# Quantised MLP: token quantising on POOL, rounding of the gated products on ACT, residual on VectorE, maxima over partitions through TensorE

**Profile.** One profiled execution on the slowest core, in us unless ns is written; L12 is line 12 of the kernel. 1 busy time (PEld: TensorE's weight loads), 2 busy tenths in 40 slices (PEclk: granted clock), 3 DMA queues, 4 the chain that ended last, 5 costly groups with the idle time before them and its releaser, 6 DMA issues. The chain is left out here.

```text
span 1186.6 us, 22398 instructions
## 1 busy us (share of the span) xinstructions
PE 902.3 (76%) x7784; PEld 749.2 (63%) x7784; DVE 679.2 (57%) x1720; ACT 497.6 (42%) x1087; POOL 416.2 (35%) x395
## 2 busy tenths in 40 slices
PE   0793289999985244999918989999998999916676
PEld 0352267777765233888717988888898889803343
DVE  3418488888864621121225576767676676538865
ACT  0214266766742260111114545455464555336621
POOL 2007445545431564600035345343444532110033
PEclk9977599999975556999966999999999999957676
DMA  9400000000006113744200000000000000000011
GB/s 185 113 1 0 1 2 2 0 0 0 0 1 214 31 35 106 228 144 148 90 20 10 2 11 7 4 10 0 8 0 8 6 0 1 1 1 1 1 29 48
DMA packets 33078, 43.56 MB, mean 37 GB/s; under 512 B 8944, under 2 KB 27394, under 8 KB 33028
## 3 DMA queue, kind: packets, MB, share of 16 engines
q1 hardware_dynamic: 23536, 33.67, 9.7%
q0 software_dynamic: 8256, 8.34, 2.7%
q10 hardware_dynamic: 1236, 0.91, 0.3%
HBM read 34.21 MB, written 9.04 MB: 36 GB/s over the span
## 5 line engine op out<-in xcount | busy, mean ns | idle before, releaser
L1438 ACT ACTIVATE ta_o_hi<-ps 128x276 fp32r<-128x276 f32 x256 | 98.9, 404 | 166.6 <-PE ps L1365 166.5
L1382 PE MATMUL ps<-ta_o_hi,tied_w_hi 128*128 128x276 f32 x512 | 160.0, 313 | 1.1 <-DVE ta_o_lo L1583 1.1
L1583 DVE TENSOR_TENSOR ta_o_lo<-ps,ta_o_hi 128x276 fp32r<-128x276 f32 x256 | 104.9, 444 | 87.2 <-ACT ta_o_hi L1438 86.7
L1383 PE MATMUL ps<-ta_o_lo,tied_w_hi 128*128 128x276 f32 x512 | 149.2, 291 | 0.0
L1384 PE MATMUL ps<-ta_o_hi,tied_w_lo 128*128 128x276 f32 x512 | 148.8, 291 | 0.0
L1702 POOL TENSOR_TENSOR ta_e<-ta_e,ta_rc 69x552 f32<-69x552 f32 x64 | 71.0, 1110 | 161.4 <-DVE ta_rc L1569 161.1
L1382 PEld LDWEIGHTS ps<-ta_o_hi,tied_w_hi 128*128 128x128 f32 x512 | 97.7, 191 | 7.0 <-issue 3.9
L717 POOL TENSOR_TENSOR at_e<-at_e,at_rc 69x552 f32<-69x552 f32 x64 | 69.6, 1107 | 80.6 <-DVE at_rc L675 80.6
L1383 PEld LDWEIGHTS ps<-ta_o_lo,tied_w_hi 128*128 128x128 f32 x512 | 97.7, 191 | 0.0
L1384 PEld LDWEIGHTS ps<-ta_o_hi,tied_w_lo 128*128 128x128 f32 x512 | 97.4, 190 | 0.0
L1363 PE MATMUL ps<-ta_at_hi,ta_xhi 69*128 69x276 f32 x256 | 79.8, 312 | 21.2 <-DVE H L1589 9.2
(11 more groups left out here) (249 smaller groups left out, 2150.5 us busy)
## 6 DMA issues: line engine op xcount, KB each, us to landing
w<-in_L_ffn_W SPq DMA_DIRECT2D x16, 1024.0 KB, 7.9
ex_tied_w<-in_L_attn_weight POOLq DMA_DIRECT2D x4, 1024.0 KB, 10.1
img_hi<-in_x SPq DMA_DIRECT2D x4, 576.0 KB, 11.7
expert_rows<-zero SPq DMA_DIRECT2D x4, 552.0 KB
ex_x<-expert_rows SPq DMA_DIRECT2D x8, 276.0 KB
expert_outputs<-ex_y SPq DMA_DIRECT2D x8, 276.0 KB
img_lo<-in_x SPq DMA_DIRECT2D x2, 576.0 KB, 18.2
out<-H SPq DMA_DIRECT2D x8, 144.0 KB
```

Of the source, the lines that this page charges most:

```text
L1382: pe.matmul(o, w_hi, o_hi, start=(g == 0 and t == 0), stop=False)
L1383: pe.matmul(o, w_hi, o_lo, start=False, stop=False)
L1438: return act.activation(dst, src, ACT.Copy)
L1583: dve.tensor_tensor(ol[g % 2][:, :, c, o:o + NT], vb[:, j, 0:CW].rearrange("p (h t) -> p h t", h=4), oh[g % 2][:, :, c, o:o + NT], ALU.sub ...
```

**Timings so far.**

| what | us |
|---|---|
| median of 3 runs | 1188.48 |
| the profiled execution's own time | 1188.33 |
| its span, first to last instruction | 1186.6 |
| scale of the tokens, reduction to scaled rs | 1048.6 to 1055.4 |
| gate and up, first quantising to last maximum | 1057.8 to 1124.8 |
| scale of the products (VectorE waits 0.49 for POOL) | 1124.8 to 1126.1 |
| down, first scaling to last addition | 1126.4 to 1182.4 |

**Computes.**

```
h = h + L1_ffn(layernorm(h))
def act_fake_quant(x, clip):             # one scale for the whole tensor
    scale = sigmoid(clip) * max(abs(x)) / 127
    return clamp(round(x / scale), -128, 127) * scale
xq   = act_fake_quant(x, clip_x)
gate = xq @ wq(w_gate).T                 # 256 -> 704
up   = xq @ wq(w_up).T
h    = act_fake_quant(silu(gate) * up, clip_down)
out  = h @ wq(w_down).T                  # 704 -> 256
```

**Modification.** POOL quantises groups 1 to 7 in gate and up with three tensor_scalar steps (one per sample, two per group), VectorE does group 0 alone, ACT no longer rounds there. VectorE takes the maximum of three blocks at once. Both maxima over partitions go through a PE transpose, a VectorE reduction of one row and a product with a row of ones. In down ACT scales the products and adds ROUND in one pass, VectorE clips in the rounded form, and VectorE adds the result to H. ACT fills the unused half of the last block in the first block.

```diff
@@ first block
 DVE dve.tensor_reduce(gmx[:], k.amx[:], X, ALU.max).then_inc(s_g, 1)
+DVE dve.wait_ge(s_gt, 1)
+DVE dve.tensor_reduce(amax[:], bk[0][0:1, 0:128], X, ALU.max).then_inc(s_g, 1)
     dve.wait_ge(s_gd, 1)
-POOL pool.partition_all_reduce(amax[:], gmx[:], 128, bass.bass_isa.ReduceOp.max).then_inc(s_gd, 1)
+POOL pool.memset(ones[:], 1.0).then_inc(s_one, 1)
+PE  pe.transpose(bk[0][0:1, 0:128], gmx[:], k.ident[:]).then_inc(s_gt, 1)
+    pe.wait_ge(s_g, 2)
+    pe.matmul(bk[1][:, 0:1], ones[:], amax[:], start=True, stop=True).then_inc(s_gd, 1)
+ACT act.activation(hh[PART[-1]:128, MI - 1, :], k.ident[...].broadcast_to(...), ACT.Copy, scale=0.0)
@@ gate and up
-POOL pool.memset(hmx[:], 0.0); pool.memset(hh[:, MI - 1, :], 0.0); two memsets of magic
-    pool.wait_ge(s_g, 1)
-    pool.partition_all_reduce(amax[:], gmx[:], 128, bass.bass_isa.ReduceOp.max).then_inc(s_gd, 1)
+POOL def quantised(n):
+        q = n % 2
+        if n >= 2:
+            pool.wait_ge(s_xb, n - 1)
+        for j in range(G):
+            b = n * G + j
+            x = pool.tensor_scalar(xq[q][:, j, :], k.sample(b), k.mv[:, b:b + 1, 0], k.rs[:, b:b + 1],
+                                   ALU.subtract, ALU.mult)
+        x.then_inc(s_q0, 1)
+        pool.wait_ge(s_q0, n + 1)
+        v = xq[q][:].rearrange("p j d -> p (j d)")
+        pool.tensor_scalar(v, v, -QMAX - 1.0, ROUND, ALU.max, ALU.add).then_inc(s_q1, 1)
+        pool.wait_ge(s_q1, n + 1)
+        if n >= 2:
+            pool.wait_ge(s_T, n - 1)
+        pool.tensor_scalar(xb[q][:].rearrange("p j d -> p (j d)"), v, ROUND + QMAX, -ROUND, ALU.min,
+                           ALU.add).then_inc(s_xb, 1)
+    pool.wait_ge(s_xb, 1)
+    for n in range(1, GN):
+        quantised(n)
 PE  (behind the last group) the same transpose and product as in the first block
-ACT rounded(*ahead) behind block 1, whole(*ahead) behind block 2 of each group
-DVE scaled(next group) ahead of block 0 of each group
+DVE quantised_first(): the three steps of POOL's quantised(n) for group 0
-DVE largest(i, q, m - 1) behind each block
+DVE largest(i, q, half) behind blocks 3 and 5: one tensor_reduce of 3 x 276 to hmx[:, r:r + 3]
@@ down
-POOL pool.wait_ge(s_dn, ...); pool.tensor_tensor(h, h, dn[q][:]..., ALU.add).then_inc(s_res, 1)
 DVE def group(i, q, nxt):
         if nxt:
-            scaled(next)     # tensor_scalar hq <- hh * ih, min; tensor_scalar hq <- max, + ROUND
-        dve.wait_ge(s_res, i * 2 + (q - 1))
+            clipped(next)    # tensor_scalar(v, v, ROUND - QMAX - 1.0, ROUND + QMAX, ALU.max, ALU.min)
         for j in range(G):
             dve.wait_ge(s_D, i * (2 * G) + (q * G + j + 1))
             dve.tensor_tensor(dn[q][:, j, :], bk[j % 4][0:NT, 0:D], srow[:], ALU.mult).then_inc(s_dn, 1)
+        dve.wait_ge(s_dn, i * (2 * G) + (q * G + G))
+        h = k.samples(i * (2 * G) + q * G, G)
+        dve.tensor_tensor(h, h, dn[q][:].rearrange("p j d -> p (j d)"), ALU.add).then_inc(s_res, 1)
+ACT rounded(i, q): wait s_hb; act.activation(hq[q][:], hh[group], ACT.Identity, bias=magic[:, 0:1], scale=ih[:, 0:1])
     order on ACT
-    whole(0, 0); whole(0, 1); loop: whole(i, 0); whole(i, 1)
+    rounded(0, 1); whole(0, 0); loop: rounded(i, 0); whole(i - 1, 1); rounded(i, 1); whole(i, 0); then whole(last, 1)
```

More of the change, by code:

```diff
@@ L1902, in mlp @@
         gmx = sb("ml_gmx", [128, 1])
-        amax = sb("ml_amax", [128, 1])
+        amax = sb("ml_amax", [1, 1])
+        ones = sb("ml_ones", [1, 128])
         sx = sb("ml_sx", [128, 1])
@@ L1914, in mlp @@
         with ExitStack() as c2:
-            s_g, s_gd, s_i = (sem(f"s_ml_{n}") for n in ("gmax", "over_partitions", "inverse"))
+            s_one, s_g, s_gt, s_gd, s_i = (sem(f"s_ml_{n}") for n in ("ones", "gmax", "gmax_turned", "over_partitions",
+                                                                      "inverse"))
             with nc.Block() as block:
@@ L1919, in _ @@
                     dve.tensor_reduce(gmx[:], k.amx[:], X, ALU.max).then_inc(s_g, 1)
+                    dve.wait_ge(s_gt, 1)
+                    dve.tensor_reduce(amax[:], bk[0][0:1, 0:128], X, ALU.max).then_inc(s_g, 1)
                     dve.wait_ge(s_gd, 1)
-                    dve.scalar_tensor_tensor(sx[:], amax[:], 1.0 / QMAX, sig[:, 0:1], ALU.mult, ALU.mult).then_inc(s_g, 1)
-                    dve.wait_ge(s_g, 2)
+                    dve.scalar_tensor_tensor(sx[:], bk[1][:, 0:1], 1.0 / QMAX, sig[:, 0:1], ALU.mult, ALU.mult).then_inc(s_g, 1)
+                    dve.wait_ge(s_g, 3)
                     dve.reciprocal(ix[:], sx[:]).then_inc(s_i, 1)
@@ L1930, in _ @@
                 def _(pool):
-                    pool.wait_ge(s_g, 1)
-                    pool.partition_all_reduce(amax[:], gmx[:], 128, bass.bass_isa.ReduceOp.max).then_inc(s_gd, 1)
+                    pool.memset(ones[:], 1.0).then_inc(s_one, 1)
+                @block.tensor
+                def _(pe):
+                    pe.wait_ge(s_g, 1)
+                    pe.transpose(bk[0][0:1, 0:128], gmx[:], k.ident[:]).then_inc(s_gt, 1)
+                    pe.wait_ge(s_one, 1)
+                    pe.wait_ge(s_g, 2)
+                    pe.matmul(bk[1][:, 0:1], ones[:], amax[:], start=True, stop=True).then_inc(s_gd, 1)
+                @block.scalar
+                def _(act):
+                    act.activation(hh[PART[-1]:128, MI - 1, :],
+                                   k.ident[PART[-1]:128, 0:1].broadcast_to([128 - PART[-1], NB * NT]), ACT.Copy, scale=0.0)
         with ExitStack() as c2:
@@ L1939, in mlp @@
             gt = [c2.enter_context(nc.sbuf_tensor(f"ml_gt{i}", [128, GT], F32)) for i in range(2)]
[L1940 to L1943, removed]
+            s_q0, s_q1, s_xb, s_T, s_xT, s_gate, s_up, s_gt, s_h, s_mx, s_g, s_gT, s_gd = (
+                sem(f"s_mg_{n}") for n in ("scaled", "rounded", "xb", "turned", "xT", "gate", "up", "silu", "h", "max",
+                                           "gmax", "gmax_turned", "scale"))
             with nc.Block() as block:
@@ L1946, in _, with quantised @@
                 def _(pool):
[L1947 to L1952, removed]
+                    def quantised(n):
+                        q = n % 2
[17 more added lines that the diff above has]
+                        quantised(n)
                 @block.tensor
@@ L1995, in _ @@
                     group(GN // 2 - 1, 1, False)
+                    pe.wait_ge(s_g, 1)
+                    pe.transpose(bk[0][0:1, 0:128], gmx[:], k.ident[:]).then_inc(s_gT, 1)
+                    pe.wait_ge(s_g, 2)
+                    pe.matmul(bk[1][:, 0:1], ones[:], amax[:], start=True, stop=True).then_inc(s_gd, 1)
                 @block.scalar
                 def _(act):
[L1999 to L2009, removed]
                     def turned(i, q):
@@ L2030, in group @@
                                            scale=sg[0:p, m:m + 1]).then_inc(s_gt, 1)
[L2031 to L2034, removed]
                             if m == MI - 2 and nxt:
                                 turned(*ahead)
-                    act.wait_ge(s_z, 4)
-                    rounded(0, 0)
-                    whole(0, 0)
                     turned(0, 0)
@@ L2051, in _, with quantised_first, largest @@
                 def _(dve):
-                    def scaled(i, q):
-                        if not (isinstance(i, int) and i == 0):
-                            dve.wait_ge(s_xb, i * 2 + (q - 1))
+                    def quantised_first():
                         for j in range(G):
-                            b = i * (2 * G) + (q * G + j)
-                            x = dve.tensor_scalar(xq[q][:, j, :], k.sample(b), k.mv[:, bass.ds(b, 1), 0],
-                                                  k.rs[:, bass.ds(b, 1)], ALU.subtract, ALU.mult)
+                            x = dve.tensor_scalar(xq[0][:, j, :], k.sample(j), k.mv[:, j:j + 1, 0], k.rs[:, j:j + 1],
+                                                  ALU.subtract, ALU.mult)
                         x.then_inc(s_q0, 1)
[L2061 to L2070, removed]
+                        dve.wait_ge(s_q0, 1)
+                        v = xq[0][:].rearrange("p j d -> p (j d)")
+                        dve.tensor_scalar(v, v, -QMAX - 1.0, ROUND, ALU.max, ALU.add).then_inc(s_q1, 1)
+                        dve.wait_ge(s_q1, 1)
+                        dve.tensor_scalar(xb[0][:].rearrange("p j d -> p (j d)"), v, ROUND + QMAX, -ROUND, ALU.min,
+                                          ALU.add).then_inc(s_xb, 1)
+                    def largest(i, q, half):
+                        r = (i * 2 + q) * MI + 3 * half
+                        dve.wait_ge(s_h, r + 3)
+                        dve.tensor_reduce(hmx[:, bass.ds(r, 3)],
+                                          hh[:, 3 * half:3 * half + 3, bass.ds(i * (2 * GT) + q * GT, GT)], X, ALU.max,
                                           apply_absolute_value=True).then_inc(s_mx, 1)
@@ L2077, in group @@
                             p = PART[m]
```

(53 more changed lines are left out.)

**Outcome.** The kernel now needs 0.98% more time.

The kernel with the change takes 1200.24 us (median of 6 runs, 1196.36 to 1201.07) against 1188.6 us (median of 6, 1185.73 to 1189.32): ratio 1.0098, 95% interval 1.0081 to 1.0115. It is slower, where 1158 us was forecast.

What follows compares the result with a forecast made beforehand. The change was taken to act in the last 138 us, where engines wait for each other in turn rather than one being full. Terms: 1188.5 - 7 + 1 - 12 - 12, about 1158 us, range 1143 to 1175.

Steps and rivals of the forecast that it cites:

- POOL's price: Gate and up: by the cast's 0.93 ns an element, POOL quantises a group's 3,072 elements in about 3 us and keeps up.
- the slower side: Whole kernel: the change makes it slower, given a chance of 0.06.
- The strongest way to end slower: Gate and up: tensor_scalar at 0.88 us plus 2.3 ns an element, 12 us a group on POOL, about 1195 us in all.
- The relief of VectorE: Gate and up: quantising, 2.0 us a group, leaves VectorE, with about 4.7 us a group left on it.
- The scale of the tokens: Ahead of gate and up: maximum through PE, fills on ACT and first quantisation kept on VectorE take 7 us off.
- the second maximum: The later maximum over partitions, its wait only 0.49 us before, gives about 1 us back.
- Down: Product down: residual leaves POOL, clip takes 1.02 us not 3.05, wait of 3.42 us for H goes; 56 us become about 45.
- the tail: End of the product down: 1 us less, counted within the 12 us taken off there.

**Why the prediction was wrong.**

The main cause of the measured outcome: the quantising on POOL takes 12.26 us a group, without a pause, and sets the pace of gate and up, which took 91.7 us and not 59.2 us. With the quantising alone put back on VectorE and ACT the kernel took 1175.52 us, gate and up 62.7 us; with POOL's steps cut to one operation, 9.33 us a group, gate and up took 71.1 us and the whole 1182.07 us in one run. From 12.26 to 9.33 us a group gate and up follows POOL's time almost microsecond for microsecond (20.6 us less for 20.5 us less on POOL), so nothing else held it there.

- **The step that failed: POOL's price.** The prediction took 0.93 ns an element from a POOL cast and made it about 3 us a group, so that POOL would keep up with 6.1 us a group on PE and gate and up would gain 12 us. A tensor_scalar with two operations took 3.63 us for 1,024 elements, 3.5 ns each, and 1.22 us for 256. The cast has no arithmetic in it. The trace before also had POOL's additions, 2.3 ns an element, by which 3,072 elements are 7 us, just under the 7.9 us that a group then took; a margin that thin was worth more than the 6 in 100 given to the slower side. In place of 12 us gained, 32.5 us were lost in this stretch. Whether PE would have kept up 6.1 us a group behind a faster POOL, no run shows.
- **The strongest way to end slower came true, with other parts.** The prediction priced it at 12 us a group on POOL and 1195 us in all, and 12.26 us and 1200 us were measured. It supposed a fixed cost of 0.88 us and 2.3 ns an element. The measured steps of 256 and 1,024 elements, 1.22 and 3.63 us, lie on a line with about 0.4 us fixed and 3.1 ns an element, an estimate from these two sizes: the element is dear, not the start. The sum agreed because one term was too high and the other too low.
- **Not a quarrel between POOL and VectorE.** POOL's step of 1,024 elements took 3.64 us beside an idle VectorE and 3.65 us beside one that worked. The Trainium skill, "GPSIMD Engine Reference", section Engine selection, says of POOL that 1-input operations are "roughly line-rate"; no tensor_scalar step here agrees, 2.77 us for 1,024 elements with one operation and 3.63 us with two, where VectorE did the two-operation step of the same size in 0.69 us.
- **The relief of VectorE was right and worth nothing.** VectorE's busy time in gate and up fell from 50 to 38 us. It waited for silu, silu for the transposes, and these for POOL's tokens.
- **The three-block maxima were not priced at all.** The sum has no term for taking the maximum of three blocks at once. It costs 3.5 us once POOL no longer sets the pace: with the quantising back on VectorE and ACT, gate and up took 62.7 us with them and 59.2 us with maxima block by block, at a granted clock of 0.72 and 0.73, and the kernel 1175.52 and 1168.94 us, the latter 0.9822 of before (0.9804 to 0.984). Of these 6.6 us, 2.5 us lie in down, where the granted clock was 0.80 and 0.86. A short maximum fills a wait that a long one leaves idle.
- **The scale of the tokens was right.** 7 us were forecast and 8.1 us came: 6.4 us from the maximum through PE and the missing fills, 1.7 us from VectorE quantising the first group alone. Of the second maximum 1 us of loss was forecast, and it lost 0.8 us.
- **Down was right in sign and short in size, and one of its reasons fell.** 12 us were forecast with the tail, 15.9 us came. The prediction gave the credit to the addition leaving POOL. With the addition put back on POOL the kernel took 1200.19 us, down 41.7 us against 40.1 us and the 56.0 us of before, with the clip at 1.01 us all the same. So 14.3 us of the gain do not need the addition's move; they came with the other part of the edit, the scaling and rounding in one pass on ACT with the order that goes with it, which leaves VectorE one operation instead of two ahead of the next group's products. Whether the move alone would have gained anything, no run shows. How the gain came about: PE's idle time in down fell from 14.9 to 9.5 us, and the same products took 30.6 us of PE and not 41.1 us, as its mean granted clock in down rose from 0.68 to 0.89. The prediction left PE between 3.5 and 6.3 us a group by its clock and did not say which; two thirds of the gain lie there.

**What to carry to other kernels.**

Price work that is moved to another engine by a row of the same operation on that engine; where there is none, take the dearest near one as the likely case, not the cheapest, and compare it with the time by group that the engine must keep. An idle engine can become the pace of the whole pipeline, and unloading the busiest one gains nothing past that point. Many short instructions that lie in waits can be cheaper than one long instruction of less total time that does not.

**What the runs showed of the hardware.**

A tensor_scalar on POOL, 69 x 1,024 fp32, took 2.77 us with one operation and 3.63 us with two, whether it wrote fp32 or bf16 and whether it took max, add or min; VectorE took 0.69 us. By comparison POOL's cast of 128 x 2,048 took 1.90 us and its addition of two 69 x 1,024 tensors 2.34 us: with a constant in place of the second tensor, the operation on POOL was dearer, not cheaper.

In down, when POOL's addition to H and VectorE's clip fell together, the one that started second paid. Before the change the addition was first, and the clip took 3.05 us and not 1.02 us; with the scaling on ACT and the addition put back on POOL, the clip was 0.28 us ahead, kept 1.01 us, and the addition took 2.94 us and not 2.34 us. The Trainium skill, "SBUF — State Buffer", section Who interferes with whom, says that a tensor_scalar in a mode that uses both ports and POOL take turns at a shared pair of ports for a whole instruction and that the order of issue decides who waits; these four durations agree, though no trace names the mode that the clip ran in. VectorE's products that read one operand from PSUM were not slowed beside POOL: 0.50 us in either kernel.

POOL's maximum over partitions kept VectorE waiting for 5.83 us the first time and for 0.49 us the second, in the same kernel before the change. After the change, through PE, the waits were 0.47 and 0.74 us the first time, 0.36 and 0.68 us the second. So the way through PE gained on the first maximum alone, and what made POOL's first one long no run shows.
